# VectorE splits a weight package in four pieces in units 1 to 4 of a group, instead of three in units 0 to 2

## What was changed

`split_weights(p, piece)` takes every fourth part of the list instead of every third: parts 0, 4, 8 in unit 1, parts 1, 5, 9 in unit 2, parts 2, 6 in unit 3 and parts 3, 7 in unit 4. The call in unit 0, which took parts 0, 3, 6, 9, is gone, and `w_made` is raised in unit 4, not in unit 2. The package of group 1, which is split ahead of the units, is also cut in four.

```diff
+PIECES = 4
...
                 if piece is not None:
-                    parts = parts[piece::3]
+                    parts = parts[piece::PIECES]
...
-                if piece in (None, 2):
+                if piece in (None, PIECES - 1):
                     dve.drain().then_inc(w_made, 1)
...
-                if t in (6, 7, 8):
+                if 6 <= t < 6 + PIECES:
                     split_weights(1, t - 6)
...
                 quantise(U, 0)
                 if r == 0 and G < NG:
                     package_scales(G + 2)
-                if r == 0 and G < NG:
-                    split_weights(G + 2, 0)
...
                 if turns:
                     take_turned(U - 1, 1)
-                if 1 <= r < 3 and G < NG:
-                    split_weights(G + 2, r)
+                if r >= 1 and G < NG:
+                    split_weights(G + 2, r - 1)
                 if 1 <= r <= 3 and more and U != 1:
                     statistics(r - 1)
                 quantise(U, 1)
```

## The computation

```python
def _gqa(q, k, v):
    scores = jnp.einsum('bsghd,btgd->bghst', q, k) * scale
    p = jax.nn.softmax(scores, axis=-1)
    return jnp.einsum('bghst,btgd->bsghd', p, v)
q  = _ln(fp8_linear(ln_out, wq));   k = _ln(fp8_linear(ln_out, wk));  v = fp8_linear(ln_out, wv)
qx = _ln(fp8_linear(ln_out, wqx));  kx, vx = split(einsum('bsi,oi->bso', cond, w_kv_x));  kx = _ln(kx)
cat = jnp.concatenate([_gqa(q, k, v), _gqa(qx, kx, vx)], axis=-1)   # 8 groups of 2 heads, d = 128
return einsum('bsi,oi->bso', fp8(cat), wproj) * (proj_in_scale * proj_w_scale)
```

## Where the time went without the edit

| | |
|---|---|
| median of 3 runs | 636.77 us (632.85 to 639.69) |
| profiled execution, its own time | 635.25 us |
| its span, slowest core | 633.5 us (cores 625.8 to 633.5) |
| TensorE busy | 534.3 us, 84% |
| VectorE busy | 434.1 us, 69% |
| ScalarE busy | 377.2 us, 60% |
| GpSimd busy | 302.6 us, 48% |
| chain that ended last | PE 32%, issue 27%, DVE 10%, POOLq 10%, ACT 8% |

### Profiler output for the unedited kernel

The page is one execution under the profiler, slowest core; times in us unless marked ns, Lnnn a source line. Parts: engine busy times, 40 slices in busy tenths (PEclk is TensorE's granted clock), DMA queues, the critical chain, the costliest instruction groups (busy, mean ns, idle before and its releaser), DMA issues.

```text
span 633.5 us, 11020 instructions; the slowest of 8 cores (625.8 to 633.5 us)
## 1 busy us (share of the span) xinstructions
PE 534.3 (84%) x3564; PEld 402.7 (64%) x3564; DVE 434.1 (69%) x1211; ACT 377.2 (60%) x714; POOL 302.6 (48%) x566
## 2 busy tenths in 40 slices
PE   0897989998899899989989989989989788867445
PEld 0365878567776777877868868777767666422132
DVE  2947652785877778687688688675677545589466
ACT  1392455568667757857857855865867455255510
POOL 2000155338547537727818726745854516334440
PEclk9995999799999999999999999999999898899958
DMA  8202020001002002002000001000730000000000
GB/s 224 82 2 100 2 100 2 2 22 80 2 0 101 2 1 101 1 1 100 2 2 34 2 2 34 1 2 1 241 133 2 0 2 0 0 1 1 1 0 17
DMA packets 5752, 22.16 MB, mean 35 GB/s; under 512 B 1216, under 2 KB 2368, under 8 KB 4288
## 3 DMA queue, kind: packets, MB, share of 16 engines
q1 hardware_dynamic: 5168, 20.88, 9.5%
q10 hardware_dynamic: 528, 0.59, 0.5%
HBM read 21.21 MB, written 0.26 MB: 34 GB/s over the span
## 4 chain that ended last, share of the span: by engine, by line
PE 32%; issue 27%; DVE 10%; POOLq 10%; ACT 8%; POOL 5%; DVEq 3%; ACTq 2%; DMA 1%; SPq 0%
PE pS L823 10%; PE pM L823 8%; PE pO L823 6%; PE pT L926 3%; ACT xp L637 3%; DVEq L1279 2%; ACTq L640 2%; ACT stage L603 1%; POOL kx L444 1%; DMA ident<-ident_in 1%; POOLq L453 1%; POOLq L547 1%; POOLq L487 1%; POOLq L455 1%; PE pT L1047 1%
## 5 line engine op out<-in xcount | busy, mean ns | idle before, releaser
L823 PE MATMUL pO<-pT_cross,v 128*128 128x256 f32 (+3 forms) x442 | 95.4, 368 | 0.0
L434 POOL TENSOR_SCALAR nat<-nat,minus_n,rstd_n 128x128 f32<-128x128 f32 x184 | 86.5, 485 | 4.1 <-issue 4.1
L823 PEld LDWEIGHTS pO<-pT_cross,v 128*128 128x128 f32 (+1 forms) x442 | 77.9, 191 | 8.6
L575 ACT ACTIVATE nat<-pM,gsp 128x256 f32<-128x256 f32 x82 | 36.1, 461 | 70.0 <-PE pM L823 68.1
L823 PE MATMUL pS<-kx,qk 128*128 128x512 f16 (+1 forms) x384 | 70.4, 333 | 7.8 <-POOL kx L444 6.6
L926 PE MATMUL pT<-ident,xp 128*128 128x128 f32 (+1 forms) x480 | 66.4, 278 | 11.8 <-DVE xp L1176 6.4
L637 ACT ACTIVATE xp<-pS,nmx,expscale 128x1601 f32<-128x1601 f32 x32 | 53.9, 1686 | 21.2 <-DVE nmx L1176 21.1
L926 PEld LDWEIGHTS pT<-ident,xp 128*128 128x128 f32 (+1 forms) x480 | 55.2, 143 | 15.8 <-DVE xp L1176 7.8
L823 PEld LDWEIGHTS pS<-kx,qk 128*128 128x128 f16 x384 | 34.7, 98 | 45.1 <-POOL kx L444 8.5
L1278 DVE TENSOR_REDUCE mx<-pS 128x1 f32<-128x1601 f32 x32 | 58.1, 1815 | 7.5 <-PE pS L823 7.3
L428 POOL TENSOR_TENSOR vare_n<-mv_q,eps_col 128x10 f32<-128x10 f32 x8 | 1.7, 209 | 123.0 <-DVE mv_q L1268 123.0
(11 more groups left out here) (275 smaller groups left out, 1159.6 us busy)
## 6 DMA issues: line engine op xcount, KB each, us to landing
wraw<-wg SPq DMA_DIRECT2D x8, 1024.0 KB, 5.0
wraw<-wp SPq DMA_DIRECT2D x8, 512.0 KB, 5.8
nat<-factors SPq DMA_DIRECT2D x1, 2048.0 KB, 8.5
nat<-ctx_t SPq DMA_DIRECT2D x2, 800.5 KB, 11.1
w16m<-wsyn SPq DMA_DIRECT2D x1, 1024.0 KB, 5.6
w16m<-wout SPq DMA_DIRECT2D x1, 1024.0 KB, 9.4
stage<-w_small ACTq DMA_DIRECT2D x1, 512.0 KB, 7.8
wraw<-w_small SPq DMA_DIRECT2D x2, 256.0 KB, 8.3
```

The source lines that it names most:

```text
L434: i = pool.tensor_scalar(rows_[:, r, :], rows_[:, r, :], minus_n[:, r:r + 1], rstd_n[:, r:r + 1], ALU.add, ALU.mult)
L575: return act.activation(o, i, ACT.Copy, scale=scale)
L823: i = pe.matmul(o, a, b, start=first and n == 0, stop=last and n == len(pairs) - 1, skip_group_check=lax)
```

## A guess before measuring

TensorE was taken to set the pace wherever it has no wait. Of 1.7 us gained per group about 0.7 us would remain; eight groups give 5.6 us, so 636.8 minus 5.6 is about 631 us, range 625 to 637.

## Measured

The changed kernel takes 633.27 us (median of 20 runs, 625.9 to 647.44), the kernel before 636.75 us (median of 20 runs), 3.5 us more. Beside the first four experiments the kernel before had only one such time (635.28 us), and beside the fifth one run (640.8 us), so these carry no interval.

The account below looks back on a forecast made before the run.

Parts of the forecast that it names:

- the give-back: Later units: VectorE's added split work, 0.7 us each in units 1 and 2, 1.2 us each in 3 and 4.
- A lighter self unit gives TensorE 1.7 us, not the 3.7 us that VectorE saves: Self unit: VectorE takes up reciprocals 3.7 us sooner without the piece, but TensorE gains only 1.7 us per group.
- Units 1 and 4 have room: Units 1 and 4: they can take the added VectorE work, estimated at 0.7 us and 1.2 us.
- The exponential of unit 4 comes late: Units 2 to 4: VectorE nearly without a gap, so this exponential comes about 0.5 us sooner, not 1.7.
- 0.7 us per group is left: Whole group: of TensorE's 1.7 us gain, about 0.7 us per group remains after the later units' added work.
- Eight like groups: Attention stage: all eight groups save alike, together 5.6 us.
- The way to a slower kernel: Units 2 to 4: 1.9 us lost against 1.7 gained, late release adding; about 641 us; slower by over 1%: 0.08.
- Where TensorE waits, it is mostly for exponentials or probabilities: Attention groups: TensorE's waits are mostly for ScalarE's exponentials or VectorE's probabilities; from the self unit 5.4 and 6.4 us.

Follow-up runs that it names:

- the first four experiments: Kernel before without unit 0's piece, 627.2 us; changed kernel without unit 3's piece, 623.4 us, without unit 4's, 636.3 us; kernel before with late package release, 633.6 us.
- the fifth: Changed kernel with the projection part (part 9) left out of unit 2's piece from group 2 on: 633.9 us, one run.

## Afterwards

### Why the prediction was right

The change made the kernel 4.0 us faster (ratio 0.9937, interval 0.9917 to 0.9957). 631 us had been forecast, 5.6 us less, from 1.7 us gained in unit 0, 1.0 us given back, and eight groups. Direction, mechanism and range held; the give-back and the count of like groups were mis-sized.

The main cause, outright: in a full group the piece taken out of the self unit lets TensorE reach the scores of unit 2 1.8 us sooner, and VectorE's longer piece in unit 2 and new piece in unit 3 take 1.4 us of it back, so that 0.4 us per group remain. With the unit 0 piece left out and nothing added, such a group took 48.0 us against 49.9 before and 49.5 with the change. With unit 3's piece alone left out of the changed kernel it took 48.6 us; with unit 4's, the same number of columns, 49.5 us. So 0.9 of the 1.4 us are unit 3's piece; the other 0.5 us is as long as TensorE's wait in unit 3 (2.8 us in five groups). That wait went when the projection part was left out of unit 2, though only 0.2 us per group came back while unit 3's piece stayed. The two were not taken out together, so unit 2's share is argued and not isolated.

- **A lighter self unit gives TensorE 1.7 us, not the 3.7 us that VectorE saves.** Right: 1.8 us. VectorE takes up the reciprocals 0.07 us behind the last exponential (310.57 to 310.64), 3.84 us before (316.44 to 320.28); TensorE had other work for the rest of that time.
- **Units 1 and 4 have room.** Right for unit 4: the changed kernel without unit 4's piece had the same attention stage, 378.3 against 378.2 us. Unit 1's longer piece was not taken out by itself; at the scores of unit 2, behind it, TensorE still had its 1.8 us (19.43 to 17.63 us from the group's first score matmul).
- **The exponential of unit 4 comes late, because VectorE is without a gap from unit 2 to unit 4.** Right in kind. Its wait for VectorE went from 0.27 to 1.35 us, and TensorE's new waits of 0.47 and 0.79 us per group sit behind the exponentials of units 3 and 4. Without unit 3's piece TensorE's wait in unit 4 is gone.
- **0.7 us per group is left.** The give-back was put at 1.0 us and is 1.4 us: groups 2 to 4 are 0.4, 0.4 and 0.3 us shorter (the last one 49.92 to 49.66 us). VectorE's added work was sized too small: 0.7 us was forecast in unit 2 and 1.1 us came (3.7 against 2.6 us), and 1.2 us in unit 3, where 1.6 us came. With it the delay of unit 4's exponential was too small, forecast to come 0.5 us sooner than before (the step from there to 0.7 us left had no reason given). Seen from the self unit's first score matmul it started at 44.71 us before (353.42 less 308.71) and at 44.38 us after (347.21 less 302.83), 0.3 us sooner, and 0.3 us is what the group of core 0 gained (49.92 to 49.59 us).
- **Eight like groups.** This missed. The trace of before already had only five waits of TensorE for VectorE's probabilities, not eight, and eight times 1.7 us is more than the 11.8 us that the prediction itself took as about the most. Groups 6 and 7 split only the projection part of a package, in unit 0 before and in unit 1 after, and add nothing in units 2 to 4. They keep what unit 0 gives: 1.1 us in group 6, and 1.8 us in group 7 to its last maximum (36.5 to 34.7 us). Group 0 became 1.0 us longer, group 1 1.5 us shorter. In group 0 unit 3's piece costs 1.9 us (48.1 us with it, 46.2 without). The sum of the stage is 5.2 us, near the forecast 5.6 us by luck, because the two errors cancel: 3.2 us in groups 0 to 6, 1.8 us in group 7, the rest the rounding of medians.
- **The way to a slower kernel, that the give-back passes the gain and the late release adds.** It did not happen. The release in unit 4 alone, with the three pieces where they were, gave 633.6 us and no new wait. Its stage was even 1.8 us shorter than before (381.6 against 383.4 us, with cores that overlap); whether the later release adds to the changed kernel's gain stays open.
- **Where TensorE waits, it is mostly for exponentials or probabilities.** Incomplete: the largest wait in this stage before was for GpSimd's low parts, 6.6 us. It is 4.3 us after the change.

The stage's 5.2 us and the measured 4.0 us agree within the interval, 2.7 to 5.3 us. The slowest of 8 cores makes the difference noisy, as told below.

### What to carry to other kernels

Work moved off a busy unit is paid for where it lands: look for the unit in which the engine has a wait for another engine behind it (here unit 4, where two 128-column parts were free) and not one in which its operations stand end to end (unit 3, where two such parts cost 0.9 us per group). Price the gain on the engine that sets the pace, follow it to the end of the period, and count the periods that are different, since the last two here gave more than half of it. An "issue" wait can hide a semaphore wait: see what ended just before the instruction that follows.

### What the runs showed of the hardware

**The slowest core is partly luck.** In the profiled execution the attention stage of the changed kernel is 377.3 to 378.8 us on all 8 cores, but the start ahead of it takes 106.3 to 113.2 us and the tail behind it 136.2 to 141.1 us. Core 7 and core 5 of the same execution, in two stretches of the start (from:to, length, busy time and instructions of PE, PEld, DVE, ACT, POOL, the granted clock, DMA share, GB/s):

```profile
80.00:100.00 20.00, 18.46 (x202) 16.11 (x201) 6.06 (x27) 12.59 (x23) 7.45 (x14) 1.00 0.22 80
100.00:120.00 20.00, 16.66 (x123) 11.97 (x121) 12.64 (x38) 12.67 (x26) 9.29 (x17) 1.00 0.01 2
```

```profile
80.00:100.00 20.00, 17.02 (x182) 14.52 (x186) 8.87 (x35) 12.08 (x23) 11.63 (x23) 1.00 0.22 79
100.00:120.00 20.00, 18.47 (x135) 14.76 (x132) 7.63 (x31) 9.68 (x18) 9.43 (x18) 0.74 0.01 2
```

Core 7 held the level of 2.4 GHz (1.00) from 100 to 120 us; core 5 spent part of it at 1.2 GHz (a mean of 0.74), after 17.02 us busy of the 20 us before. From 40 to 80 us core 5 had means of 0.76 and 0.90, core 7 of 0.83 and 1.00. Core 5's attention stage begins 6.9 us later (113.2 against 106.3 us), its tail is 4.6 us longer (why was not isolated), and it sets the time. In the profiled execution of the kernel without unit 4's piece (635.1 us) three cores had a long tail, of 141.3 to 142.4 us, beside an unchanged stage. A change to the stage is read from the stage.

**VectorE beside GpSimd.** In unit 3 the two hi parts of 128 columns took 0.59 us in the changed kernel, beside a GpSimd TENSOR_SCALAR of 0.52 us (its median is 0.45 us), and 0.89 us in the run without the projection part in unit 2, where they fell on a GpSimd TENSOR_TENSOR of 0.67 us. The two lo parts took 0.89 us in the changed kernel, beside GpSimd's TENSOR_TENSOR of 0.66 us at 341.41, and 0.61 us in that run, where GpSimd had finished. The Trainium skill, "SBUF — State Buffer", section "Who interferes with whom", says that some VectorE instructions share a port pair with GpSimd, that whoever issues first has it for the whole instruction, and that the other one waits. The slower rows agree with it in kind; the 0.59 us beside a busy GpSimd shows that not every overlap costs VectorE time, and no run here isolates the port.
